# Own step orders for the first and last batches, score banks for the last two batches' experts, and idle transposes on TensorE

### What is the reference?

```python
x = x + xattn(layernorm(x), ctx)        # ctx: 2048 x 512 per batch; softmax(x ctx^T) ctx
x = x + attn(layernorm(x), ...)         # 16 heads of 32, low-rank q/k/v, rope, causal mask, then Wc
x = x + ffn(layernorm(x), Wr, A, Bw)    # ffn(h) = h + gated sum of the 2 best of 8 experts of rank 64,
                                        # picked per batch from the first token's logits h[:, 0] @ Wr.T
```

### What was edited?

`FIRST` gets another order and ends elsewhere, `ROUND` runs twelve times, and a new `LAST` spells out the steps of the last batches. For batches 14 and 15 (`b >= WIDE`) the output projection writes `bank_s[0]` and the expert stage `bank_s[1]`, both once the last cross probabilities have been turned. `keep_busy` (letter `D`) transposes the identity eight times into a bank that holds nothing then: 11 such steps in `FIRST`, 8 in `LAST`. The orders of the other engines are rewritten in the same way.

```diff
+WIDE = NB - 2
+WARM, WARM_EARLY = 19, 11
 FIRST = {
-    "pe": "QSWSWSSSWSWWSSTWWTVVTWVWVTVWVVWWVQVnSppSSSSrSrSSpTTsVTtVVtvtVVTtvVvQvVyVoSSSSnfSgpSppmrSreSsTTVtT"
-          "tVVvt",
+    "pe": "DDDDDQDWSWSSSWSSSWSWWTWVVTTWWDDVWWTWVVVVVQDDDnSSpSpSprrSSSSsTTtVVVvttTVvTtVvvQVVVySoSSSfnSgpppSS"
+          "mrreSsTTVttVtvTV",
...
 ROUND = {
-    "pe": "eSsTTTVtVtVvTvtVVtvVQvVyVoSSSSnfSgppSpmSrr",
+    "pe": "VtTvVVtvTtVVvQvVyVSoSSSnfSgppSSpmrreSsTTVt",
...
+LAST = {
+    "pe": "VtTvVVtTvtVVvQVvVSySoSSnSfppgrSprSSmeTTsVVttVTVVTtvVQvtVVvvVySoSSnSfpgSppSrrSSmeTsTVTtVtTVtvVtvVv"
+          "vVVyVonDpprfprgsDDttvttvmvvDyeoDDfDgmeD",
...
+        out_bank = lambda b: bank_s[0] if b >= WIDE else bank_b[2]
+        expert_bank = lambda b: bank_s[1] if b >= WIDE else bank_b[3]
...
                     if j < 2:
                         go.wait_ge(y_moved, 4 * (b - 1) + j + 1)
+                    elif b > WIDE:
+                        go.wait_ge(y_moved, 4 * (b - 1) + 3)
                     else:
                         go.wait_ge(attended, b)
...
-                if b:
+                if b > WIDE:
+                    go.wait_ge(y_moved, 4 * b)
+                elif b:
                     go.wait_ge(summed, b)
...
-                go.wait_ge(y_moved, 4 * b + 3)
-                project(bank_b[2], wc_hi, wc_lo, 0).then_inc(attended_raw, 1)
+                if b >= WIDE:
+                    go.wait_ge(probT_low, 4 * NB)
+                    if b > WIDE:
+                        go.wait_ge(attended, b)
+                else:
+                    go.wait_ge(y_moved, 4 * b + 3)
+                project(out_bank(b), wc_hi, wc_lo, 0).then_inc(attended_raw, 1)
...
+            def keep_busy(k):
+                go.wait_ge(ident_landed, 16)
+                if k >= WARM_EARLY:
+                    go.wait_ge(crossed, NB)
+                for _ in range(2):
+                    transpose4((bank_t if k < WARM_EARLY else bank_o)[:, :], [ident[:, :]] * 4)
```

More of the change, by code:

```diff
@@ L33 @@
 W_PLACE = [i for i, kind in enumerate(STREAM) if kind == "w"]
+WIDE = NB - 2
+WARM, WARM_EARLY = 19, 11
 LOW_BY = "dddpdddpdddpdddp"
 FIRST = {
-    "pe": "QSWSWSSSWSWWSSTWWTVVTWVWVTWVVWWVQVnSppSSSSrSrSSpTTsVTtVVtvtVVTtvVvQvVyVoSSSSnfSgpSppmrSreSsTTVtT"
-          "tVVvt",
-    "act": "HHQHHWHWHHWHHWWHETEWEHTHWHETWWTHHWHWWWQHWHnHHrHHrHHqHkHHHEEvTEuETHxxmHTxHmmHxT",
-    "dve": "QLzLlLWLMMWQLLWMWMLNWLTLWTWLWTRLTzWWLWWWXlnLaLWrQLLrMLLMMLMNLvLTsssTLhsTLRcLzhhTchccLyLlX",
-    "pool": "1LL1LL2Lrr1Lv",
@@ L45 @@
-    "sp": "PxPPPPPPPxPPPPPPPPPPPPPPPPPPPPPPPPPPPxPPPPPPPPPPPPPPPPx",
+    "pe": "DDDDDQDWSWSSSWSSSWSWWTWVVTTWWDDVWWTWVVVVVQDDDnSSpSpSprrSSSSsTTtVVVvttTVvTtVvvQVVVySoSSSfnSgpppSS"
+          "mrreSsTTVttVtvTV",
+    "act": "HHHHQHWHHWWHHWEWEETHWHHTWHWTWHEWWHWHTHWHQWnHHHrHrHHHvqkHHuHHEETxETxmExHHmTxHmT",
+    "dve": "QLzLLlLWMLWLMWMWMNQLWTLWLWTTzWLWLWLRWTWLXlnWLaWLQrLLrMvLMzMLMNssTLLsTshLcLhLThThccLcL",
+    "pool": "1LLL1L2Lr1rLv",
+    "sp": "xPPPPPPPPPPxPPPPPPPPPPPPPPPPPPPPPPxPPPPPPPPPPPPPPPPPPPPPPPPPxPP",
@@ L46 @@
 }
 SKIP = {
[5 rows of a table removed]
[5 rows of a table added]
 }
 ROUND = {
-    "pe": "eSsTTTVtVtVvTvtVVtvVQvVyVoSSSSnfSgppSpmSrr",
[L56 to L59, removed]
-}
-ONCE = {"peW": 12, "actW": 14, "dveW": 14, "spP": STREAM.count("w")}
+    "pe": "VtTvVVtvTtVVvQvVyVSoSSSnfSgppSSpmrreSsTTVt",
+    "act": "HHQHyHHHHnfHrgHHrvHqkHuHEETxTxEmxmHETxHmTHm",
+    "dve": "QLLLirMrmvLeMNsTssLshTcLhzTcLThhcclLyLLRXonMfLaMgL",
@@ new lines @@
+    "pool": "1LL23LrrLv",
+    "sp": "PEPPPPPPPPPPOPxPPPP",
+}
+ROUNDS = 12
+LAST = {
+    "pe": "VtTvVVtTvtVVvQVvVSySoSSnSfppgrSprSSmeTTsVVttTVVTtvVQvtVVvvVySoSSnSfpgSppSrrSSmeTsTVTtVtTVtvVtvVv"
+          "vVVyVonDpprfprgsDDttvttvmvvDyeoDDfDgmeD",
+    "act": "HHQHyHHHHHnfHgHrHrHvkquHEETExxTmHxTHmExmHTmHHQyHHHHfnHrHHgHrHvqkuHHEETExTxmHHxmTExmHTmQHHyHHHnfH"
+           "HHrHgHrHvqukHHEETxTxHmEmETxxHTHmmHQHHyHHnfHHHHrrgHHvHuqkHEETxETxmHxETHmxmHTmHQHHHyHnHfHrHHrHgqHv"
+           "kHHEETuETExxHHTmxmHTmxQHHmHyHHHHnHHfrHgrvHHqukEHEETExTHxmHxmTxmHmTynrqfrvkugxxmxmxmmyfg",
+    "dve": "QLLirLrMLmveMNsTsssThLcLThzRLhThcLlccLLyXMnLofaQMLLrrgMzLiLvMNmLeTsssTLLLhTshThcclLhccRLyLXonfaL"
+           "MLLrMgrLMiLvMNmeLTsLssTLhsLRThchhTcccyXnaorfrvgsissshhchchccmyeofgime",
+    "pool": "1LL231rrLvLLL23rr1LLvLL23rL1rvLLL23rrLv1LLL23rL1rvLLL23Lrr1LvLL23rL1rvLLL23rLrLvL23rrv3",
+    "sp": "PPEPPPPPPPPPPOPPPPPEPPPOEOEO",
+}
@@ L65, in in_order @@
+ONCE = {"peW": 12, "actW": 14, "dveW": 14, "spP": STREAM.count("w"), "peD": WARM}
 def in_order(engine, steps):
     taken, skip = dict.fromkeys(steps, 0), dict(SKIP[engine])
-    total = {letter: NB * ROUND[engine].count(letter) + ONCE.get(engine + letter, 0) for letter in steps}
     def take(letter):
-        if taken[letter] < total[letter]:
-            steps[letter](taken[letter])
-            taken[letter] += 1
+        steps[letter](taken[letter])
+        taken[letter] += 1
     for letter in FIRST[engine]:
@@ L76, in in_order @@
         take(letter)
-    while taken != total:
+    for _ in range(ROUNDS):
         for letter in ROUND[engine]:
@@ L82, in in_order @@
                 take(letter)
+    for letter in LAST[engine]:
+        take(letter)
+    for letter in steps:
+        assert taken[letter] == NB * ROUND[engine].count(letter) + ONCE.get(engine + letter, 0), (engine, letter)
 def low_count(n, by):
@@ L430, in turn_third @@
                     go.wait_ge(summed, b)
-                transpose4(bank_b[3][:, :], chunks(xn3)).then_inc(third_turned, 1)
+                if b >= WIDE:
+                    go.wait_ge(probT_low, 4 * NB)
+                transpose4(expert_bank(b)[:, :], chunks(xn3)).then_inc(third_turned, 1)
             def gate(b):
@@ L436, in gate @@
                 for c in range(KD):
-                    last = eng.matmul(bank_b[3][:, 0:E], tT3[:, c * P:c * P + 1].to_broadcast([P, P]),
+                    last = eng.matmul(expert_bank(b)[:, 0:E], tT3[:, c * P:c * P + 1].to_broadcast([P, P]),
                                       wr[:, c * E:(c + 1) * E], start=c == 0, stop=c == KD - 1)
@@ L444, in middle @@
                 for c in range(KD):
-                    last = eng.matmul(bank_b[3][:, 0:T], ya[:, c, :], tT3[:, c * P:(c + 1) * P],
+                    last = eng.matmul(expert_bank(b)[:, 0:T], ya[:, c, :], tT3[:, c * P:(c + 1) * P],
                                       start=c == 0, stop=c == KD - 1)
@@ L450, in experts_out @@
                 go.wait_ge(mid_scaled, b + 1)
-                eng.matmul(bank_b[3][:, :], midT[:, :], yb[:, :], start=True, stop=True).then_inc(ffn_raw, 1)
-            in_order("pe", {"Q": query, "S": score_piece, "T": turn_prob, "V": value_piece, "W": fold,
+                eng.matmul(expert_bank(b)[:, :], midT[:, :], yb[:, :], start=True, stop=True).then_inc(ffn_raw, 1)
+            def keep_busy(k):
[4 more added lines that the diff above has]
+                    transpose4((bank_t if k < WARM_EARLY else bank_o)[:, :], [ident[:, :]] * 4)
+            in_order("pe", {"D": keep_busy, "Q": query, "S": score_piece, "T": turn_prob, "V": value_piece, "W": fold,
                             "n": turn_normed, "p": project_in, "r": turn_roped, "s": self_scores, "t": turn_self,
@@ L569, in third_copy @@
                     go.wait_ge(mids, b)
-                eng.activation(tT3[:, :], bank_b[3][:, :], ACT.Copy).then_inc(third_copied, 1)
+                eng.activation(tT3[:, :], expert_bank(b)[:, :], ACT.Copy).then_inc(third_copied, 1)
             def gate_exps(b):
@@ L748, in attend @@
                 go.wait_ge(attended_raw, b + 1)
-                eng.tensor_tensor(x1, bank_b[2][:, :], x1, ALU.add).then_inc(attended, 1)
+                eng.tensor_tensor(x1, out_bank(b)[:, :], x1, ALU.add).then_inc(attended, 1)
                 go.wait_ge(attended, b + 1)
@@ L765, in gate @@
             def gate(b):
-                logits = bank_b[3][:, 0:E]
+                logits = expert_bank(b)[:, 0:E]
                 go.wait_ge(gate_logits, b + 1)
@@ L789, in scale_middle @@
                     go.wait_ge(ffn_raw, b)
-                eng.tensor_scalar(midT[:, :], bank_b[3][:, 0:T], gt[:, 5:6], None, ALU.mult).then_inc(mid_scaled, 1)
+                eng.tensor_scalar(midT[:, :], expert_bank(b)[:, 0:T], gt[:, 5:6], None, ALU.mult).then_inc(mid_scaled, 1)
             def sum_out(b):
@@ L794, in sum_out @@
                 go.wait_ge(residual, b + 1)
-                eng.tensor_tensor(xn3[:, :], bank_b[3][:, :], x1_of(b), ALU.add).then_inc(summed, 1)
+                eng.tensor_tensor(xn3[:, :], expert_bank(b)[:, :], x1_of(b), ALU.add).then_inc(summed, 1)
             eng.memset(powm[:, :], -0.5).then_inc(powm_set, 1)
```

### What does the profiler show before the change?

One profiled execution on the slowest core, in us unless ns is written; L12 is line 12 of the kernel. 1 busy time (PEld: TensorE's weight loads), 2 busy tenths in 40 slices (PEclk: granted clock), 3 DMA queues, 4 the chain that ended last, 5 costly groups with the idle time before them and its releaser, 6 DMA issues.

```text
span 857.2 us, 13475 instructions
## 1 busy us (share of the span) xinstructions
PE 790.2 (92%) x4768; PEld 632.8 (74%) x4768; DVE 671.4 (78%) x1329; ACT 520.0 (61%) x959; POOL 291.8 (34%) x165
## 2 busy tenths in 40 slices
PE   4898999998999999999999999999999999999863
PEld 3787767786877787787778777787778787777642
DVE  3557797888889798888888897988888897978342
ACT  3455854848576684948486665849485766747230
POOL 1112434243353524244243535242342535322100
PEclk9989999999999999999999999999999999999865
DMA  8666736455565565765565655656556755560101
GB/s 292 239 228 237 262 136 238 147 185 193 173 239 181 204 200 164 240 194 191 182 246 172 221 174 197 221 171 226 179 210 184 242 190 195 187 206 28 26 13 37
DMA packets 63442, 159.64 MB, mean 186 GB/s; under 512 B 22288, under 2 KB 22544, under 8 KB 63376
## 3 DMA queue, kind: packets, MB, share of 16 engines
q1 hardware_dynamic: 62944, 158.36, 56.1%
q10 hardware_dynamic: 432, 0.43, 0.1%
HBM read 154.57 MB, written 4.19 MB: 185 GB/s over the span
## 4 chain that ended last, share of the span: by engine, by line
PE 71%; DVE 14%; issue 7%; ACT 4%; DMA 3%; SPq 1%; POOL 0%; ACTq 0%; POOLq 0%; DVEq 0%
PE bank_cross_out L335 6%; PE bank_cross_out L338 6%; PE bank_cross_out L336 6%; PE bank_scores L312 6%; PE bank_scores L309 5%; PE bank_scores L310 5%; PE bank_self L282 5%; PE bank_self L275 5%; PE bank_self L284 4%; DVE ctx_low L613 4%; PE bank_self L283 4%; PE bank_scores L275 4%; PE bank_self L349 3%; DVE stats L599 3%; PE bank_transposed L275 2%
## 5 line engine op out<-in xcount | busy, mean ns | idle before, releaser
L469 ACT ACTIVATE ctx_high<-ctx_raw 128x1024 fp32r<-128x1024 f32 x256 | 263.4, 1073 | 78.4 <-PE bank_scores L312 38.1
L824 POOL TENSOR_TENSOR ctx_low<-ctx_raw,ctx_high 128x1024 fp32r<-128x1024 f32 x64 | 172.8, 2699 | 306.6 <-ACT ctx_high L469 306.6
L613 DVE TENSOR_TENSOR ctx_low<-ctx_raw,ctx_high 128x1024 fp32r<-128x1024 f32 x192 | 245.4, 1282 | 12.2 <-ACT ctx_high L469 12.0
L309 PE MATMUL bank_scores<-ctx_high,cross_qT_high 128*128 128x512 f32 x256 | 111.2, 434 | 1.4 <-DVE cross_qT_low L630 1.4
L335 PE MATMUL bank_cross_out<-ctx_high,cross_probT_high 128*128 128x512 f32 x256 | 110.2, 430 | 0.7 <-DVE cross_probT_low L655 0.7
L312 PE MATMUL bank_scores<-ctx_low,cross_qT_high 128*128 128x512 f32 x256 | 103.5, 404 | 2.8 <-DVE ctx_low L613 2.8
L840 POOL TENSOR_TENSOR qk_roped<-qk_roped,rope_scratch 128x256 f32<-128x256 f32 x32 | 49.1, 1533 | 156.2 <-DVE qk_roped L704 156.2
L310 PE MATMUL bank_scores<-ctx_high,cross_qT_low 128*128 128x512 f32 x256 | 101.8, 398 | 0.0
L338 PE MATMUL bank_cross_out<-ctx_low,cross_probT_high 128*128 128x512 f32 x256 | 101.4, 396 | 0.0
L336 PE MATMUL bank_cross_out<-ctx_high,cross_probT_low 128*128 128x512 f32 x256 | 100.5, 393 | 0.0
L818 POOL TENSOR_TENSOR stats<-stats,minus_half 128x1 f32<-128x1 f32 x48 | 53.0, 1105 | 71.6 <-DVE stats L603 71.6
(11 more groups left out here) (105 smaller groups left out, 1487.2 us busy)
## 6 DMA issues: line engine op xcount, KB each, us to landing
ctx_raw<-ctxT SPq DMA_DIRECT2D x128, 512.0 KB, 4.3
ctx_raw<-ctxN SPq DMA_DIRECT2D x128, 512.0 KB, 4.6
ctx_raw<-wdT SPq DMA_DIRECT2D x12, 512.0 KB, 4.3
x_in<-x SPq DMA_DIRECT2D x16, 256.0 KB, 4.9
expert_A<-expA SPq DMA_DIRECT2D x32, 128.0 KB, 2.6
expert_B<-expB SPq DMA_DIRECT2D x32, 128.0 KB, 2.9
out<-x_normed_third SPq DMA_DIRECT2D x16, 256.0 KB, 4.2
ctx_raw<-wc SPq DMA_DIRECT2D x2, 512.0 KB, 3.9
```

The source lines that it names most:

```text
L309: eng.matmul(bank, qh, th, start=kk == 0, stop=False)
L469: eng.activation(hi[:, n % SPLIT, :], raw[:, slot, :], ACT.Copy).then_inc(ctx_high, 1)
L613: eng.tensor_tensor(lo[:, n % SPLIT, :], raw[:, C_PLACE[n] % RAW, :], f32(hi[:, n % SPLIT, :]), ALU.subtract).then_inc(low_dve, 1)
L824: eng.tensor_tensor(lo[:, n % SPLIT, :], raw[:, C_PLACE[n] % RAW, :], f32(hi[:, n % SPLIT, :]), ALU.subtract).then_inc(low_pool, 1)
```

### What were the times without the change?

| what | value |
|---|---|
| median of 3 runs | 861.06 us (858.03 to 864.07) |
| the profiled execution's own time | 858.95 us |
| its span | 857.2 us |
| mean granted TensorE clock | 0.969 |
| TensorE (PE) busy | 790.2 us, 92% |
| VectorE (DVE) busy | 671.4 us, 78% |
| ScalarE (ACT) busy | 520.0 us, 61% |
| GpSimd (POOL) busy | 291.8 us, 34% |
| chain that ended last | PE 71%, DVE 14%, issue 7%, ACT 4%, DMA 3% |

### Did it help?

| what | before | after |
|---|---|---|
| median, 12 runs each, same chip | 858.30 us (852.21 to 864.82) | 864.29 us (862.03 to 870.16) |
| profiled execution, own time | 858.95 us | 870.16 us |
| its span | 857.2 us | 868.4 us |
| mean granted TensorE clock | 0.969 | 0.986 |
| busy PE / DVE / ACT / POOL | 790.2 / 671.4 / 520.0 / 291.8 us | 798.8 / 686.0 / 522.3 / 244.1 us |

What follows compares the result with a forecast made beforehand. The prediction took TensorE to bound the kernel, over 90% busy in an unchanged middle, with time to win only at the ends: 12 us (end) + 3 + 3 us (start) = 18 us, so 843 us, range 835 to 853.

Steps and rivals of the forecast that it cites:

- I take the middle as unchanged: Third to 37th slice: TensorE is over 90% busy there, so time comes back only at the two ends; no size given.
- 12 us forecast: Stretch from 790 us on: shorter path and full clock give 12 us; the last steps stay slow.
- 7 of the 12: End: idle transposes keep full clock for batch 15's projections, self stage and output projection; 3, 2 and 2 us.
- batch 14's gate and experts leaving the path: End: score banks take the gate (about 2 us) and experts with their sum (about 3 us) off the path, 5 us.
- 6 us forecast: Start: 3 us from half clock ending earlier, 3 us from slow matmuls behind token waits and around 47 us.
- filling the first wait with transposes: Start, up to about 24 us: half clock should end earlier, 3 us, though five idle steps may delay the first query.
- slow matmuls around 47 us: Start: these and the slow matmuls behind the normalised-token waits go, 3 us; the waits themselves are shortened little.
- 6.9 us wait for the last batch's experts: End: nothing bridges this wait, so the last two steps stay slow.
- The way to the slower side: Half-clock transposes delay first query and late steps 5 us each, rounds gain small waits: 866 us; within 1% 0.10.

### Why was the prediction wrong?

**The main cause.** The change rewrote the order that every engine repeats in the twelve rounds between the ends, and that order makes a steady round 49.6 to 50.8 us long where it was 47.4. The fifteen rounds, some single longer ones among them, took 28.8 us more, against the 17.6 us that the two ends gain in the same two traces; the medians moved by +6.0 us. With only the middle orders put back the kernel took 840.8 us, 0.9755 of the kernel before, and its rounds 47.4 us.

**What the longer round is made of.** TensorE's waits in a round went from 1.0 to 3.7 us, at an unchanged clock. Two misplacements bring them:

- VectorE does two low parts of context (each a subtraction over 128x1024 values) ahead of the cross output, and they meet GpSimd's low part: 4.56 us where two alone take 2.35. The cross output (VectorE's step that closes a batch's cross-attention) comes 5.1 us after the last value matmul (1.6 before), and TensorE waits 1.0 and 0.4 us for the normalised tokens and 0.7 us for a low part. With the second low part moved behind the attention sum, and nothing else, the kernel took 856.8 us. With GpSimd's root moved ahead of its low part instead, the pair took 2.35 us where the engines did not meet, the cross output came 2.9 us after the value matmul, and the kernel took 861.3 us.
- The experts' weights are requested behind context pieces whose buffers come free late: 0.9 us of waiting. With the request three pieces earlier alone it took 861.4 us.

With both mended, the low part then between cross output and sum, it took 842.2 us, 0.9834 of the kernel before, and a round 47.3 us. Against the full change the ratio fell by 0.012 with the low part moved, by 0.010 with the earlier request and by 0.024 with both. In the single traces the fifteen rounds became shorter by 9.2 and 2.4 us with one, and by 28.0 us with both. So the two together are shown to be the cause, and the share of each is not; whether each hides a part of the other stays open.

**The step that failed.** The prediction said that TensorE is over 90% busy in the middle, "and I take the middle as unchanged". The first half was right but for the slices with an 8 (the fourth and the tenth), and the conclusion was not. A busy share of 98% in a round says that the old order had left TensorE almost nothing to wait for; it says nothing of a new order, whose every step is placed anew on five engines that each work in order. The diff showed `ROUND` rewritten on all five. A difference of 1 us in a round is worth 15 us here, so this term had to have a size and a wide range, and it was given zero; it measured 28.8 us in the traces.

**The end: 12 us forecast, 11.4 us measured, for a partly wrong reason.** 7 of the 12 were put down to the clock that the idle transposes would keep up, and 5 to batch 14's gate and experts leaving the path. Without the transposes the end still took 55.6 us, against 54.5 with them and 65.9 before: orders and banks bring 10.3 of the 11.4. A good part of that is the clock all the same, 0.83 without the transposes against 0.71 before. TensorE has 204 matmuls behind the last cross output in both, and is busy with them for 33.9 us where it was 40.6, and idle for 21.7 us where it was 25.3. So 6.7 us came from shorter busy time and 3.6 us from waits, about the 7 and somewhat under the 5 of the forecast; what was wrong is that the idle transposes were needed for it. The likely reason is that the new order leaves fewer gaps; no run shows it, and orders and score banks were not tested apart.

**The start: 6 us forecast, 6.2 us measured, in part by the mechanism named; that the size fits is luck.** The forecast had 3 us from filling the first wait with transposes, so that half clock ends earlier, and 3 us from slow matmuls around 47 us. The second stretch at half clock, from 43.6 to 50.4 us before, is gone. A wait of 2.8 us for the cross probabilities just ahead of it, which the forecast had not counted, is gone too. The first part gave little in this trace: the same 32 weight matmuls and 12 score matmuls are done at 24.0 us, before at 24.5. TensorE's timeline at the start of the kernel with the full change (start, busy stretch, what):

```profile
4.06 5.92 PE L295 MATMUL bank_transposed<-identity 128*128 128x128 f32 x40 [4.06 <-DMA identity<-ident_t]
11.13 0.66 PE L295 MATMUL bank_scores<-identity,x_normed_first 128*128 128x128 f32 x4 [1.14 <-DVE x_normed_first L645]
...
16.16 0.50 PE L329 MATMUL bank_scores<-ctx_high,cross_qT_high 128*128 128x512 f32 x1 [1.77 <-DVE cross_qT_low L668]
16.50 0.39 PE L330 MATMUL bank_scores<-ctx_high,cross_qT_low 128*128 128x512 f32 x1
...
17.70 0.63 PE L332 MATMUL bank_scores<-ctx_low,cross_qT_high 128*128 128x512 f32 x1
...
24.25 0.39 PE L330 MATMUL bank_scores<-ctx_high,cross_qT_low 128*128 128x512 f32 x1
```

0.39 us is the full clock (2.4 GHz) and 0.63 the half (1.2 GHz). It was full at 11 us; after sixteen short weight matmuls and a wait of 1.8 us it was half again from 17.3 to 23.9 us. That is not what the steps always do. In the trace of the kernel with the old middle, whose first steps are the same, the clock stayed full, there and up to the first cross output, which came at 61.7 us:

```profile
16.20 0.50 PE L317 MATMUL bank_scores<-ctx_high,cross_qT_high 128*128 128x512 f32 x1 [1.77 <-DVE cross_qT_low L656]
...
17.25 0.40 PE L318 MATMUL bank_scores<-ctx_high,cross_qT_low 128*128 128x512 f32 x1
```

Of six traces with these first steps two kept the full clock (first cross output at 61.7 us in both), and three had the one stretch at half clock (64.8 to 65.4 us). In the sixth the query itself came 3.2 us late, at 14.35 us, and two stretches ran at half clock (70.3 us). By these traces a stretch costs some 3 us (64.8 against 61.7), and between 61.7 and 70.3 us the start varies by more than the 6 us in question. Without the transposes, in a trace whose query was as late (14.49 us), the first cross output still came at 67.5 us, again with two such stretches. Before there is one trace only, with 71.0 us. That the start gained is likely; how much, and how much of it the transposes bring, stays open.

**What else was right.** The 6.9 us wait for the last batch's experts stayed, unbridged. The transposes did not hold up the first query (it began at 11.1 us, before at 11.4). The way to the slower side, at 866 us, had two parts: "the new orders add small waits in each round", which happened, and transposes that delay the query and the late steps, which did not. The measured 0.7% is within the 1% to which the forecast gave 10 chances in 100; slower by over 1% had 3.

### What carries over to other kernels?

Where a change rewrites a loop that runs a dozen times, price the loop first: read one steady round of each engine, ask of every step moved what it now stands ahead of, and multiply by the rounds. An engine at 98% gives no safety; it is the one with everything to lose from a step put one place too early on its neighbour. When a repeated wait is removed and the round shrinks by less than the wait, look for the next one before dropping the theory: here one move took the ratio from 1.0074 to 0.9951, the other to 0.9972, and both, the first in another place, to 0.9834. And look at the start and the end in several traces before saying what they gained.

### What did the runs show of the hardware?

VectorE and GpSimd, each subtracting two fp32 tiles of 128x1024 in SBUF, did not run side by side. VectorE's first part began at 363.58 us, and GpSimd's, begun at 363.70, took 3.35 us in place of 2.4. VectorE's second part ended at 368.1 us, 1.1 us after GpSimd's end at 367.05: it did its 1.2 us of work only once GpSimd was through. With GpSimd's step moved away, the pair took 2.35 us.

The Trainium skill, "SBUF — State Buffer", section "SBUF: two separate sides", says that a VectorE instruction with two SBUF inputs and a GpSimd instruction that reads SBUF take one port pair as an exclusive lock for the whole instruction, the first to start winning. These times agree: each of the three subtractions ends its own time of work behind the end of the one before it.

Another step of VectorE was held up in the same way. At the start of the kernel its normalising of the first tokens (128x512) took 0.55 us with the full change, and 2.55 us in two other traces, where GpSimd had begun a low part 0.06 us ahead of it. That is 2 of the 3.2 to 3.4 us by which the first query came late there; the rest is that the constants landed 1.2 us later.

Transposes of an identity raised TensorE's clock. After 40 of them and a wait of 0.8 to 1.2 us the query's four transposes took 0.66 us, in five of the six traces that have them; in the sixth, after a wait of 4.1 us, they took 1.11 us, as they did without any transposes ahead (1.09 us, twice).

The same steps did not always keep that clock. After sixteen matmuls of 64 columns and a wait of 1.8 us it fell to half within 1.3 us of further matmuls in three traces, and stayed full in two. Nothing in these traces shows what decided between the two.
